# A token layer with a bidirectional scan and routed experts: gates with channels on partitions and applied to y in the tail, 192 input channels split as 128 + 64 with the 64-row pieces paired, second norm on ScalarE

**Profile.** One profiled execution on the slowest core, in us unless ns is written; L12 is line 12 of the kernel. 1 busy time (PEld: TensorE's weight loads), 2 busy tenths in 40 slices (PEclk: granted clock), 3 DMA queues, 4 the chain that ended last, 5 costly groups with the idle time before them and its releaser, 6 DMA issues.

```text
span 966.3 us, 16501 instructions
## 1 busy us (share of the span) xinstructions
PE 824.4 (85%) x6076; PEld 750.7 (78%) x6077; DVE 709.0 (73%) x778; ACT 674.1 (70%) x1232; POOL 557.6 (58%) x351
## 2 busy tenths in 40 slices
PE   0487797799998999989999899995857899999991
PEld 0234333699998999989999899985746899999990
DVE  3899489688999999999999999998548222222224
ACT  0133566899999999999999999961221566666651
POOL 6335300389997899978999799890000344444420
PEclk9978765799999999999999999997665899999996
DMA  5011300345474664744646557459452111111105
GB/s 91 1 65 66 134 5 25 115 115 157 130 178 165 180 165 138 163 164 115 185 129 161 174 124 220 110 134 324 118 152 77 42 41 41 41 41 41 37 25 203
DMA packets 36868, 110.90 MB, mean 115 GB/s; under 512 B 8936, under 2 KB 16640, under 8 KB 35784
## 3 DMA queue, kind: packets, MB, share of 16 engines
q1 hardware_dynamic: 25752, 76.41, 24.2%
q0 software_dynamic: 8352, 27.07, 14.0%
q10 hardware_dynamic: 2704, 6.61, 1.8%
HBM read 87.11 MB, written 22.97 MB: 114 GB/s over the span
## 4 chain that ended last, share of the span: by engine, by line
PE 51%; DVE 21%; ACT 13%; POOL 7%; issue 5%; DMA 1%; another core or an unknown queue 0%; ACTq 0%; DVEq 0%; POOLq 0%; SPq 0%
PE ps L1377 15%; PE ps L1624 11%; DVE arena L843 8%; PE ps L1634 8%; PE ps L1478 8%; ACT arena L1215 5%; POOL arena L610 5%; ACT arena L1198 3%; PE ps L1437 3%; DVE arena L725 2%; PE ps L1548 2%; ACT arena L1201 2%; PE ps L1419 1%; DVE stats L656 1%; PE ps L1409 1%
## 5 line engine op out<-in xcount | busy, mean ns | idle before, releaser
L610 POOL TENSOR_TENSOR arena<-arena 128x1024 f32<-128x1024 f32 x192 | 395.2, 2283 | 112.6 <-DVE arena L843 109.4
L843 DVE TENSOR_TENSOR_SCAN arena<-arena,ps 128x1024 f32<-128x1024 f32 x192 | 426.6, 2277 | 27.3 <-PE ps L1478 24.9
L1377 PE MATMUL ps<-ident,arena 128*128 128x128 f32 (+3 forms) x2622 | 347.9, 280 | 89.5 <-DVE arena L725 41.1
L1377 PEld LDWEIGHTS ps<-ident,arena 128*128 128x128 f32 (+3 forms) x2622 | 302.3, 144 | 105.3 <-issue 40.9
L1215 ACT ACTIVATE arena<-arena,neg_a 128x510 f32<-128x510 f32 x384 | 241.3, 713 | 0.0
L614 POOL DMA_INDIRECT arena<-x_rows,arena x39 | 37.7, 967 | 187.7 <-DVE arena L1018 96.1
L1038 DVE TENSOR_SCALAR ln_in<-ps 128x768 f32<-128x768 f32 x39 | 37.3, 958 | 93.3 <-PE ps L1624 93.3
L1478 PE MATMUL ps<-arena,ln_in 128*128 128x128 f32 x768 | 103.6, 279 | 0.0
L1478 PE MATMUL ps<-arena 128*128 128x128 f32 x768 | 102.3, 277 | 0.0
L1478 PEld LDWEIGHTS ps<-arena,ln_in 128*128 128x128 f32 x768 | 95.5, 195 | 0.0
L1478 PEld LDWEIGHTS ps<-arena 128*128 128x128 f32 x768 | 94.2, 193 | 0.0
(11 more groups left out here) (209 smaller groups left out, 861.0 us busy)
## 6 DMA issues: line engine op xcount, KB each, us to landing
arena<-b_rows SPq DMA_DIRECT2D x64, 512.0 KB, 3.9
arena<-ws SPq DMA_DIRECT2D x16, 576.0 KB, 6.4
arena<-wf POOLq DMA_DIRECT2D x16, 576.0 KB, 7.2
arena<-hf POOLq DMA_DIRECT2D x16, 576.0 KB, 8.0
gates_dram<-arena SPq DMA_DIRECT2D x4, 1536.0 KB, 5.1
summed_first<-arena SPq DMA_DIRECT2D x8, 576.0 KB, 5.5
summed_second<-arena SPq DMA_DIRECT2D x8, 576.0 KB, 6.4
arena<-gates_dram ACTq DMA_DIRECT2D x3, 1536.0 KB, 11.0
```

The lines of the kernel that those rows point to most:

```text
L610: g_.tensor_tensor(state[i % STATES], state[i % STATES], c_bc[u % C_BUFS], ALU.mult).then_inc(s_mul, 1)
L843: v.tensor_tensor_scan(o, a, x, 0.0, ALU.mult, ALU.add).then_inc(s_scan, 1)
L1377: return mm(o, src, ident[at:at + parts, at:at + parts], start=start, stop=True, is_transpose=True, skip_group_check=True)
```

**Starting point.**

| what | value |
|---|---|
| median of 3 runs | 966.7 us (965.87 to 968.57) |
| profiled execution, its own time | 968.03 us |
| its span in the profile | 966.3 us |
| mean granted TensorE clock | 0.904 |
| busy PE / DVE / ACT / POOL | 824.4 / 709.0 / 674.1 / 557.6 us |
| front up to the last convolutions (0 to 104 us): busy PE / DVE / POOL | 58.1 / 78.6 / 51.5 us |
| rest of the front (104 to 172): busy PE / DVE / ACT | 52.0 / 52.1 / 45.2 us |
| scan (172 to 648): busy PE / DVE / ACT / POOL | 455.3 / 447.2 / 463.9 / 422.8 us |
| tail (648 to 752): busy PE / DVE / ACT | 67.1 / 70.2 / 21.5 us |
| slot loop (752 to 945): busy PE / DVE / ACT | 191.3 / 50.9 / 113.4 us |

**Reference program.**

```python
h = tok_ref(x, emb_table, spos0, spos1)                      # (8, 256, 192)
# state-space layer, on layernorm(h)
xz = layernorm(x, gamma_in, beta_in) @ W_in                  # 192 -> 2 * 384: a second norm on a normed x
xi, z = jnp.split(xz, 2, axis=-1)
u = jax.nn.silu(depthwise_conv1d(xi, conv_w, conv_b))
y = merge_w[0] * y_f + merge_w[1] * y_b                      # scans of u, forwards and backwards
y = layernorm(y, gamma_out, beta_out) * jax.nn.silu(z)       # the gates
out = y @ W_out + residual                                   # 384 -> 192
# experts, on layernorm(h): top 2 of 8, softmax gates
W1 = wf1 + mg1 * ws1 + hf1                                   # 192 x 768
h = jnp.square(jnp.maximum(flat_x @ W1 + bb1, 0.0))
W2 = wf2 + mg2 * ws2 + hf2                                   # 768 x 192
y = h @ W2 + bb2
```

**Change tried.** Silu(z) is made with channels on partitions (each z product has 512 token columns), stored once and loaded during the scan. The tail norms y with tokens on partitions, transposes it, applies the output-norm parameters per partition as ScalarE takes it out of the banks, and VectorE multiplies by the gates there. GpSimd's products go. The 192 channels become 128 + 64: the 64-row pieces of two output blocks stand on partitions 0 to 63 and 64 to 127 and go to different banks, one after the other. The bias of the first expert product moves from a weight row to columns that VectorE adds; VectorE also squares. ScalarE does the second norm. The diff, cut to its core:

```diff
-        sz = [cut([TG, DI]) for _ in range(2)]
-        gate_in = [cut([2, TG, DI]) for _ in range(2)]
+        sz = [cut([DB, GT]) for _ in range(NG)]
...
-        w_in_sb = cut([KT, 2 * DI], parts=KC)
+        w_in_a = cut([2 * DI])
+        w_in_b = cut([2 * DI])
...
-        w1 = cut([E, KT, H], parts=KC + 1)
+        w1 = cut([E, WC])
+        used[0] = w1_at + E * KT * H
         w2_at = used[0]
         w2 = cut([E, HB, C])
-        slot_x_t = [cut([KT, P], parts=KC + 1) for _ in range(2)]
-        x_cur = [cut([C]) for _ in range(2)]
-        w1_cur = [cut([KT, H], parts=KC + 1), ln_flat[0:KC + 1, KT * H:2 * KT * H].rearrange("p (a b) -> p a b", b=H)]
+        slot_x_t = [cut([2, P]) for _ in range(2)]
+        x_cur = [cut([2 * P]) for _ in range(2)]
+        w1_cur = [cut([WC]), ln_flat[:, KT * H:KT * H + WC]]
...
-                sp.wait_ge(s_gate_in, g + 1)
-                sp.dma_start(gates_dram[g], gate_in[g % 2].rearrange("p a b c -> p (a b c)")).then_inc(s_gate_st[g % 2], 16)
+                if g == 0:
+                    sp.wait_ge(s_sz0, 1)
+                else:
+                    sp.wait_ge(s_sz, DB * (g + 1))
+                sp.dma_start(gates_dram[g], sz[g].rearrange("p a b -> p (a b)")).then_inc(s_sz_st, 16)
+            for j in range(HB):
+                sp.dma_start(b1_sb[:, :, j], b1[0, :, P * j:P * (j + 1)].rearrange("e p -> p e"), allow_slow_non_contiguous=True).then_inc(s_b1, 16)
...
+                for g in range(NG):
+                    if u == (UG * (g + 1) + C_BUFS + 1 if g + 1 < NG else UG + C_BUFS + 2):
+                        sp.dma_start(gate_back[g].rearrange("p a b -> p (a b)"), gates_dram[g]).then_inc(s_gate_ld[g], 16)
...
-                pool.wait_ge(s_sz, TG * (g + 1))
-                if g >= 2:
-                    pool.wait_ge(s_gate_st[g % 2], 16)
-                for i in range(2):
-                    last = g_.tensor_tensor(gate_in[g % 2][:, i], sz[g % 2], gb_out_sb[:, i:i + 1, :].to_broadcast([P, TG, DI]), ALU.mult)
-                last.then_inc(s_gate_in, 1)
-                if g < 2:
-                    half = slice(HT * g, HT * (g + 1))
-                    pool.wait_ge(s_lnin, g + 1)
-                    g_.tensor_tensor(resid[:, half, :], resid[:, half, :], ln_in[:, half, :], ALU.add).then_inc(s_res, 1)
+            pool.wait_ge(s_conv, 1)
+            for h in range(2):
+                half = slice(HT * h, HT * (h + 1))
+                pool.wait_ge(s_lnin, h + 1)
+                g_.tensor_tensor(resid[:, half, :], resid[:, half, :], ln_in[:, half, :], ALU.add).then_inc(s_res, 1)
...
-            def norm_in(g):
-                if g >= 2:
-                    dve.wait_ge(s_xn_ps, g - 1)
-                for t in range(TG):
-                    i = g * TG + t
-                    last = v.tensor_scalar(xn[g % 2][:, t, :], ln_in[:, i, :], rs2[:, i:i + 1], None, ALU.mult)
-                last.then_inc(s_xn, 1)
...
-            def gate_y(g):
-                dve.wait_ge(s_gate_ld[g], 16)
+            def norm_y(g):
                 for t in range(TG):
                     i = TG * g + t
-                    st(v.scalar_tensor_tensor(y_all[g][:, t, :], y_all[g][:, t, :], mv[:, i, 0:1], gate_back[g][:, 0, t, :],
-                                              ALU.subtract, ALU.mult))
-                st.wait()
-                for t in range(TG):
-                    i = TG * g + t
-                    last = v.scalar_tensor_tensor(y_all[g][:, t, :], y_all[g][:, t, :], rs[:, i:i + 1], gate_back[g][:, 1, t, :],
-                                                  ALU.mult, ALU.add)
+                    last = v.tensor_scalar(y_all[g][:, t, :], y_all[g][:, t, :], mv[:, i, 0:1], rs[:, i:i + 1], ALU.subtract, ALU.mult)
                 last.then_inc(s_yn, 1)
+            def gate_y(g):
+                dve.wait_ge(s_gate_ld[g], 16)
+                for blk in range(DB):
+                    dve.wait_ge(s_yt, DB * g + blk + 1)
+                    v.tensor_tensor(y_t[g % 2][:, blk, :], y_t[g % 2][:, blk, :], gate_back[g][:, blk, :], ALU.mult).then_inc(s_yg, 1)
...
-            gate_y(0)
+            norm_y(0)
             keep_y(NG - 1)
             moments_y(NG - 1)
+            norm_y(1)
+            gate_y(0)
             for g in range(NG):
-                if g + 1 == NG - 1:
+                if g + 2 == NG - 1:
                     dve.wait_ge(s_rstd_y, 2)
                     newton(TG * (NG - 1), TG, mv, rs)
+                if g + 2 < NG:
+                    norm_y(g + 2)
+                add_layer(g)
                 if g + 1 < NG:
                     gate_y(g + 1)
-                add_layer(g)
                 norm_x(g)
...
-                bank = H_BANKS[half]
-                v.tensor_scalar(h_t[half].rearrange("p (a b) c -> p a (b c)", a=2), ps[:, bank:bank + 2, 0:HH], 0.0, None, ALU.max).then_inc(s_hr, 1)
+                bias = w1_cur[half][:, WB:WC]
+                for i in range(2):
+                    hid = h_t[half][:, 3 * i:3 * (i + 1), :]
+                    added = v.tensor_tensor(hid, ps[:, H_BANKS[half] + i, 0:HH].rearrange("p (a b) -> p a b", b=P),
+                                            bias[:, 3 * i:3 * (i + 1)].unsqueeze(2).to_broadcast([P, 3, P]), ALU.add)
+                    if i == 0:
+                        added.then_inc(s_hb, 1)
+                        dve.wait_ge(s_hb, s + 1)
+                    else:
+                        added.then_inc(s_hr, 1)
+                        dve.wait_ge(s_hr, s + 1)
+                    v.scalar_tensor_tensor(hid, hid, 0.0, hid, ALU.max, ALU.mult).then_inc(s_h[i], 1)
...
+            def norm_in(g):
+                act.wait_ge(s_rs2, g // 2 + 1)
+                if g >= 2:
+                    act.wait_ge(s_xn_ps, g - 1)
+                for t in range(TG):
+                    i = g * TG + t
+                    st(a.activation(xn[g % 2][:, t, 0:C], ln_in[:, i, :], ACT.Copy, scale=rs2[:, i:i + 1]))
+                st.wait()
+                a.activation(xn[g % 2][:, :, C:2 * P], xn[g % 2][:, :, P:C], ACT.Copy).then_inc(s_xn, 1)
...
+            norm_in(0)
+            norm_in(1)
             select_exp(1)
             keep_xn_t(0)
             keep_xn_t(1)
+            def keep_z(g, blk, func):
+                act.wait_ge(s_z, DB * g + blk + 1)
+                a.activation(sz[g][:, blk, :], ps[:, 5 + blk, :], func).then_inc(s_sz, 1)
+            def keep_u(g, blk):
+                act.wait_ge(s_conv, DB * g + blk + 1)
+                a.activation(u_all[g][:, blk, :], conv[g % 2][:, blk, :], ACT.Silu).then_inc(s_u, 1)
+            for blk in range(DB):
+                keep_z(0, blk, ACT.Copy)
             norm_roots(1)
-            for g in range(NG):
-                if 0 < g < NG - 1:
-                    keep_xn_t(g + 1)
-                if g >= 2:
-                    act.wait_ge(s_gate_in, g - 1)
-                for t in range(TG):
-                    n = TG * g + t
-                    act.wait_ge(s_z, n + 1)
-                    a.activation(sz[g % 2][:, t, :], ps[:, 5 + n % 3, 0:DI], ACT.Silu).then_inc(s_sz, 1)
-                for blk in range(DB):
-                    act.wait_ge(s_conv, DB * g + blk + 1)
-                    a.activation(u_all[g][:, blk, :], conv[g % 2][:, blk, :], ACT.Silu).then_inc(s_u, 1)
+            norm_in(2)
+            norm_in(3)
+            act.wait_ge(s_sz, DB)
+            a.activation(sz[0], sz[0], ACT.Silu).then_inc(s_sz0, 1)
+            for blk in range(DB):
+                keep_z(1, blk, ACT.Silu)
+            for blk in range(DB):
+                keep_u(0, blk)
+            keep_xn_t(2)
+            for blk in range(DB):
+                keep_u(1, blk)
+            keep_z(2, 0, ACT.Silu)
+            keep_z(2, 1, ACT.Silu)
+            keep_u(2, 0)
+            keep_z(2, 2, ACT.Silu)
+            keep_xn_t(3)
+            keep_u(2, 1)
+            keep_u(2, 2)
+            keep_z(3, 0, ACT.Silu)
+            keep_z(3, 1, ACT.Silu)
+            keep_u(3, 0)
+            keep_z(3, 2, ACT.Silu)
+            keep_u(3, 1)
+            keep_u(3, 2)
...
-                a.activation(y_t[g % 2], ps[:, 0:DB, :], ACT.Copy).then_inc(s_yt, 1)
+                for blk in range(DB):
+                    a.activation(y_t[g % 2][:, blk, :], ps[:, blk, :], ACT.Identity, scale=gb_out_sb[:, 0, blk:blk + 1],
+                                 bias=gb_out_sb[:, 1, blk:blk + 1]).then_inc(s_yt, 1)
...
-                a.activation(x_cur[half], slot_rows[:, bass.ds(s, 1), :].rearrange("p a c -> p (a c)"), ACT.Copy).then_inc(s_xc, 1)
+                row = slot_rows[:, bass.ds(s, 1), :].rearrange("p a c -> p (a c)")
+                a.activation(x_cur[half][:, 0:C], row, ACT.Copy)
+                a.activation(x_cur[half][:, C:2 * P], row[:, P:C], ACT.Copy).then_inc(s_xc, 1)
...
-            def square(s, half):
-                act.wait_ge(s_hr, s + 1)
-                a.activation(h_t[half], h_t[half], ACT.Square).then_inc(s_h, 1)
```

(184 more changed lines are left out.)

36 lines of the change are left out of this document (9 added, 27 removed).

**Outcome.** Change in run time: -2.4%.

The changed kernel takes 943.51 us (median of 4 runs, 942.22 to 947.83); the kernel before takes 967.63 us beside it (965.87 to 969.73). The ratio is 0.9758, with a 95% interval of 0.9718 to 0.9797: 24 us less. The profiled execution of the changed kernel is the longest of the four, 947.83 us, with a span of 946.1 us and a mean granted clock of 0.912.

What follows compares the result with a forecast made beforehand. TensorE was taken to bound the slot loop, VectorE's second norms to lie on the front's chain. From 966.7 us, 15 (front), 3 (tail) and 18 (loop) came off: about 931 us, range 918 to 952.

Steps and rivals of the forecast that it cites:

- The loop: Slot loop: at best five of twelve 64-row records hide, 0.59 us per slot, 23 us over 39 slots; taken as 18 us.
- The doubt about loads: Slot loop: weight loads of the two array halves might not overlap; the kernel would then take 949 us.
- its slower ending: Slot loop: each 64-row piece drains the array, 0.1 us per record, 47 us over 39 slots, 996 us; chance of slower 0.03.
- VectorE beside the loop: Slot loop: VectorE's four half-width passes, about 2.3 us with its store, still fit in 4.3 us.
- The front: Front: without VectorE's stretched norms (5.73 and 9.46 us), u's last gate comes 15 us earlier, TensorE's paired products keeping up.
- The tail: Tail: VectorE starts sooner, the out-product waits for a VectorE pass, TensorE stays the bound: 3 us less.

**Why the prediction was right in direction, with every term too large.**

The kernel went from 967.6 to 943.5 us; 931 was forecast, with 918 to 952 as the range. The main cause of the gain is the slot loop: in the profiles it went from 193.9 to 181.3 us, 12.6 of the 20.2 us between the two spans. It gains because the 64-row pieces of two blocks, on different halves of the array, run at the same time; with the same pieces in another order, three of one half ahead of three of the other, a slot took 4.85 us again, as in the old kernel, and the run 954.7 us. The second cause is the front, 8 to 11 us.

**The loop: forecast 18 us, measured 12.6.** The step was that of the twelve trace records of a slot's six 64-row pieces at best five hide behind others, 0.59 us a slot, cut down because the loads might not overlap. Six hide: matmuls and loads of the two halves go in pairs at the pace of one, so 12 records of 0.112 us cost six steps and 0.67 us is saved. What this term of the sum lacked is the price of leaving full products for half products and coming back. In the changed kernel's trace a slot is only 4.85 - 4.53 = 0.32 us shorter, so 0.35 of the 0.67 is given back. With three such switches a slot instead of one, and everything else the same, a slot took 5.31 us, 0.39 for each more, and the kernel 977.2 us. The doubt about loads was answered the favourable way, and the loss came at the place where the forecast had put its slower ending, a drain of the array, but once a switch and not once a piece. The Trainium skill, "TensorEngine Tiling (Array Packing)", section "Key Properties", states both: tiles load and multiply in parallel, and changing the tiling mode drains TensorE. The traces agree: 12 loads of the two halves fit in 0.75 us, and each way there and back costs 0.35 to 0.39 us; that a drain is what costs it, no trace shows.

**VectorE beside the loop: right.** Its passes were forecast to fit under TensorE. VectorE is busy for 97.5 of the loop's 181.3 us, and TensorE for 179.2.

**The front: forecast 15 us, measured 9.8 to the last silu, 8 to 11 to the end of the front.** The step was that VectorE's two late norms, 15 us on the chain, were long because GpSimd multiplied gates beside them. That is shown, with GpSimd's additions to the residual beside the products: with the products gone and these norms still on VectorE, four operations took 1.00 us instead of 9.46, and the kernel kept 22 of its 24 us.

The size was off because the next limit is near: the forecast wanted TensorE's paired products to keep up, and they do not. Moving only the norm in the old kernel brought 4.3 us (0.5 to 5.1 by the interval): VectorE then waited up to 4.23 us at a time for TensorE's in-projection, which took 11.2 us a group. In the changed kernel it takes 11.6 us a group (82.44 - 70.89), and VectorE waits 1.88 and 3.22 us ahead of the convolutions of groups 1 and 3. The products themselves went from 10.3 to 8.9 us a group, with three switches between full and half products in each, but TensorE now stands idle for 1.54 us a group until ScalarE has taken the transposed norm out, which the old order hid behind the z products. ScalarE's queue also holds the copies of z ahead of the norm roots of the second half, so that this half's first root starts 1.8 us after its statistics are ready, and its norm ends at 57.16 instead of 54.65 us. So the 15 us did stand on the old chain, but the chain through TensorE's in-projection, next to it, was shorter by less than that. How much the pairing in the in-projection is worth by itself was not tried. The Trainium skill, "GPSIMD Engine Reference", section "Specifications", says that GpSimd shares its access to the on-chip memory with VectorE, with contention where VectorE's instruction runs in a mode that takes two ports or reads two inputs from there; the pairs of durations here agree that the two collide, and show no mode.

**The tail: forecast 3 us less, measured next to nothing from the change itself.** The step was that VectorE starts earlier while TensorE's work stays the bound. From the load of the out-projection's weights to the fourth and last out-product the old tail took 46.8 us; three further kernels that keep the changed tail took 46.9 to 47.1. One step did get shorter: from the second to the third out-product 15.2 us became 11.8 to 11.9, since the old gate passes stood ahead of VectorE's addition there. But the first out-product comes 12.3 to 12.7 us after that load instead of 9.5, as the transposes, ScalarE's parameters and VectorE's gates now lie ahead of it. Between the last two it is 13.8 us now and 13.7 before: an out-product releases VectorE's addition and moments, these ScalarE's root, and behind it in ScalarE's queue stands the copy that the previous group's routing product needs, ahead of the next out-product. Nothing that the change moved is in that ring.

The changed kernel's own profile shows 49.1 us for the same stretch, because its second out-product ran at a granted clock of 0.56, near the lower of the two levels (1.2 GHz), and took 7.04 us, where it took 4.17 before and 4.18 in the three others at the full 2.4 GHz. Up to the first slot the three kernels took 98.3 to 98.5 us against 100.1, but that is behind the last out-product, where the routing's same 32 records took 8.6 to 8.7 instead of 10.6 us, at a granted clock of 0.61 to 0.62 instead of 0.50. This was read from the traces, not tried.

**What to carry to other kernels.**

Pieces of 64 rows on the two halves of the array are worth pairing, but count the switches between full and half products: here each costs about what three hidden records of 0.112 us bring, so gather all half products of a stage behind all full ones. When short operations of one engine show times that are several times their usual, see what its neighbour does in those microseconds, and then ask what waits next: the gain is the distance to the next limit, not the time taken away. And when a stage moves by a few microseconds in one profile, look for the granted clock in it and for the same stage in other runs before giving the change the credit.

**What the runs showed of the hardware that was not expected.**

Half-array products overlap even where the program does not alternate them: with three pieces of one half ahead of three of the other, 12 records took about 9 steps of 0.112 us, not the 10 or 11 that had been expected, and a record of the second half started beside the third record of the first. Partners need not be neighbours, though in these runs only neighbours overlapped fully (6 steps).

In the slot loop, at a granted clock of 0.99, the records of a 128 x 128 float32 product start 0.112 us apart, loads and matmuls alike; with halves on different rows two loads and two matmuls share one such step.

Beside GpSimd, VectorE's norm operations with operands in the on-chip memory did not slow down but waited: in the old kernel three of the four of one group ended 0.12 us after a GpSimd operation ended, and the four took 9.46 us instead of 1.00.
